# Attention and a pooled non-local block on one core: the order of tasks set anew

**Profile.** One profiled execution on the slowest core, in us unless ns is written; L12 is line 12 of the kernel. 1 busy time (PEld: TensorE's weight loads), 2 busy tenths in 40 slices (PEclk: granted clock), 3 DMA queues, 4 the chain that ended last, 5 costly groups with the idle time before them and its releaser, 6 DMA issues.

```text
span 273.7 us, 3607 instructions
## 1 busy us (share of the span) xinstructions
PE 261.5 (96%) x1178; PEld 163.4 (60%) x1178; DVE 181.3 (66%) x307; ACT 147.2 (54%) x226; POOL 178.4 (65%) x103
## 2 busy tenths in 40 slices
PE   3799999999999999999999999999999999979995
PEld 3785685656456655558644555665666665536861
DVE  3779789978397748765638956776882160475934
ACT  2547236446846574345636547333845689733472
POOL 8201823867989769864935989998899998910000
PEclk9999799999999999999999999999999999999999
DMA  6805001121000031000013001000000000000314
GB/s 215 284 18 139 0 1 38 31 61 26 1 3 20 20 79 39 0 0 4 9 30 77 2 15 24 0 4 1 0 0 3 0 0 2 0 0 2 112 44 153
DMA packets 5201, 9.97 MB, mean 36 GB/s; under 512 B 896, under 2 KB 1088, under 8 KB 5184
## 3 DMA queue, kind: packets, MB, share of 16 engines
q1 hardware_dynamic: 5040, 9.74, 12.6%
q10 hardware_dynamic: 144, 0.01, 0.0%
HBM read 3.42 MB, written 2.10 MB: 20 GB/s over the span
## 4 chain that ended last, share of the span: by engine, by line
PE 90%; DVE 6%; DMA 1%; issue 1%; ACT 0%; SPq 0%
PE ps L1088 22%; PE ps L1072 12%; PE ps L991 11%; PE ps L1073 10%; PE ps L925 8%; PE ps L926 7%; PE ps L927 7%; DVE mx L809 4%; PE ps L1002 3%; PE ps L1049 3%; PE ps L1055 3%; PE ps L936 2%; DMA xs<-x 1%; PE ps L1043 1%; DVE q L802 1%
## 5 line engine op out<-in xcount | busy, mean ns | idle before, releaser
L498 POOL TENSOR_TENSOR esum<-esum,ex 128x1024 f32<-128x1024 f32 x47 | 112.2, 2387 | 18.2 <-ACT ex L691 14.3
L809 DVE TENSOR_REDUCE mx<-ps 128x1 f32<-128x512 f32 x128 | 82.8, 682 | 36.8 <-PE ps L991 35.6
L691 ACT ACTIVATE ex<-ps 128x1024 f32<-128x1024 f32 x64 | 65.2, 1023 | 50.4 <-PE ps L1073 50.0
L1088 PE MATMUL ps<-ex,vt 128*64 128x512 f32 x256 | 61.9, 604 | 0.0
L1072 PE MATMUL ps<-qhh,khl 128*128 128x512 f32 x128 | 52.5, 411 | 0.0
L1073 PE MATMUL ps<-q,k 128*128 128x512 f32 x128 | 50.2, 392 | 0.0
L991 PE MATMUL ps<-khl,qhh 128*128 128x512 f32 (+1 forms) x128 | 48.4, 420 | 0.8 <-DVE mx L809 0.2
L991 PEld LDWEIGHTS ps<-khl,qhh 128*128 128x128 f32 (+1 forms) x128 | 23.3, 187 | 20.6 <-DVE mx L809 8.8
L1072 PEld LDWEIGHTS ps<-qhh,khl 128*128 128x128 f32 x128 | 24.0, 188 | 17.2 <-issue 9.9
L1088 PEld LDWEIGHTS ps<-ex,vt 128*64 128x64 f32 x256 | 15.9, 136 | 29.5 <-issue 26.8
L824 DVE RECIPROCAL rden<-rden 128x128 f32<-128x128 f32 x32 | 28.9, 929 | 5.5 <-ACT rden L611 5.2
(11 more groups left out here) (137 smaller groups left out, 373.4 us busy)
## 6 DMA issues: line engine op xcount, KB each, us to landing
xs<-x SPq DMA_DIRECT2D x8, 256.0 KB, 5.3
qhh<-qhh SPq DMA_DIRECT2D x16, 128.0 KB, 2.3
k<-khl SPq DMA_DIRECT2D x8, 256.0 KB, 3.6
out<-xs SPq DMA_DIRECT2D x8, 256.0 KB, 2.0
wraw<-w_all SPq DMA_DIRECT2D x1, 640.0 KB, 8.0
wraw<-w_all SPq DMA_DIRECT2D x1, 512.0 KB, 6.0
q<-stage SPq DMA_DIRECT2D x16, 2.0 KB
ww<-ww_all SPq DMA_DIRECT2D x1, 128.0 KB, 7.7
```

Of the source, the lines that this page charges most:

```text
L498: nc.gpsimd.tensor_tensor(e, a, ex[:, g % EXP_BUFS, :], ALU.add).then_inc(summed, 1)
L691: nc.scalar.activation(ex[:, g % EXP_BUFS, :], flat[:, cols(g % 2, 2 * HALF)], ACT.Exp, scale=SCALE).then_inc(exp_done, 1)
L809: nc.vector.tensor_reduce(mx[:, u % 2, j, n:n + 1], w, axis=AX.X, op=ALU.max).then_inc(freed["dve"], 1)
L1088: last = nc.tensor.matmul(ps[half(h), ACC, :], vt[:, p // 2, t, c:c + HC], ex[:, g % EXP_BUFS, cols(h)], start=(t == 0), stop=(t == TILES ...
```

**Old kernel.**

- time, median of 3 runs: 276.15 us (275.81 to 276.46)
- the profiled execution: its own time: 275.45 us
- its span in the profile: 273.7 us
- PE busy: 261.5 us (96%)
- DVE busy: 181.3 us (66%)
- POOL busy: 178.4 us (65%)
- ACT busy: 147.2 us (54%)
- chain of waits: PE 90%, DVE 6%, DMA 1%, issue 1%

**Task.**

```python
h_ = group_norm(x, gn_scale, gn_bias)
q, k, v = [conv1x1(h_, w, b).reshape(b, 4, 64, 1024) for w, b in (...)]
scores = einsum('bhcn,bhcm->bhnm', q, k) * 256 ** -0.5
out = einsum('bhnm,bhcm->bhcn', softmax(scores, -1), v)
x = x + conv1x1(out, wo, bo)

g_x = maxpool2(einsum('bchw,oc->bohw', x, g_w) + g_b)
f = einsum('bnc,bck->bnk', x, maxpool2(x))
y = einsum('bnk,bko->bno', softmax(f, -1), g_x)
x = batch_norm(einsum('bchw,oc->bohw', y, W_w) + W_b) + x
```

**Change tried.** Places of the tasks.

Only the four tables change; no task is added or dropped, and the engines' code is the same. The 23 `warm` products are split 5, 3 and 15 instead of 4, 1 and 18. In the prologue `k` (0, 0) goes ahead of `q` (0, 0) and `fold` moves in from the fill; in the fill `k` (1, 0) comes in from the loop, and `lo` of `k` (0, 1) goes out to the loop's first place. In the loop nearly every `max` and `values` has a new place. The tail is permuted slightly. Lines left out are marked by "...".

```diff
 LOOP = {
...
 2: [
-        (0, 'max', (3, 1, 0)), (1, 'recip', (0, 2)), (1, 'max', (3, 5, 0)), (2, 'values', 13), (2, 'values', 14),
-        (2, 'values', 15), (2, 'max', (3, 5, 1)), (3, 'max', (3, 3, 0)), (5, 'max', (3, 6, 1)),
-        (6, 'lo', ('q', (2, 0))), (6, 'acc', 1), (6, 'k', (2, 0)), (7, 'k', (2, 1)), (7, 'den', 1), (8, 'onorm', 0),
-        (8, 'values', 16), (8, 'values', 17), (8, 'lo', ('k', (2, 0))), (8, 'max', (3, 7, 0)), (10, 'q', (2, 1)),
-        (10, 'recip', (0, 3)), (10, 'max', (3, 7, 1)), (12, 'lo', ('q', (2, 1))), (13, 'values', 18),
-        (15, 'recip', (1, 0)), (15, 'v', (1, 0)), (17, 'lo', ('k', (2, 1))), (17, 'max', (4, 1, 0)),
-        (18, 'max', (4, 4, 1)), (19, 'shift', 3), (20, 'recip', (1, 1)), (20, 'values', 19), (20, 'values', 20),
-        (20, 'values', 21), (20, 'max', (4, 5, 0)), (20, 'max', (4, 0, 0)), (21, 'max', (4, 6, 0)),
-        (22, 'recip', (1, 2)), (22, 'max', (4, 4, 0)), (23, 'max', (4, 7, 0)),
+        (0, 'recip', (0, 2)), (1, 'max', (3, 5, 0)), (1, 'values', 10), (1, 'values', 11), (1, 'lo', ('q', (2, 0))),
+        (1, 'values', 12), (1, 'values', 13), (2, 'values', 14), (2, 'values', 15), (3, 'acc', 1),
+        (3, 'max', (3, 1, 0)), (5, 'max', (3, 1, 1)), (5, 'max', (3, 7, 0)), (5, 'k', (2, 0)), (5, 'max', (3, 6, 1)),
+        (7, 'k', (2, 1)), (7, 'lo', ('k', (2, 0))), (7, 'recip', (0, 3)), (8, 'max', (3, 7, 1)), (8, 'q', (2, 1)),
+        (9, 'lo', ('k', (2, 1))), (10, 'max', (4, 4, 0)), (12, 'den', 1), (12, 'shift', 3), (13, 'max', (4, 5, 0)),
+        (13, 'lo', ('q', (2, 1))), (15, 'recip', (1, 0)), (16, 'v', (1, 0)), (17, 'max', (4, 1, 0)), (17, 'onorm', 0),
+        (17, 'max', (4, 0, 1)), (19, 'recip', (1, 1)), (20, 'max', (4, 7, 0)), (20, 'values', 16), (20, 'values', 17),
+        (20, 'values', 18), (20, 'max', (4, 5, 1)), (22, 'max', (4, 4, 1)), (23, 'max', (4, 3, 1)),
 ],
 3: [
-        (0, 'recip', (1, 3)), (0, 'max', (4, 5, 1)), (1, 'values', 22), (1, 'values', 23), (2, 'onorm', 1),
-        (4, 'max', (4, 3, 1)), (4, 'max', (4, 0, 1)), (5, 'v', (1, 1)), (5, 'acc', 2), (5, 'max', (4, 2, 0)),
-        (5, 'max', (4, 3, 0)), (6, 'max', (4, 6, 1)), (7, 'max', (4, 2, 1)), (7, 'max', (4, 1, 1)), (7, 'values', 24),
-        (7, 'values', 25), (8, 'den', 2), (8, 'v', (1, 2)), (9, 'max', (4, 7, 1)), (12, 'max', (5, 1, 0)),
-        (13, 'max', (5, 1, 1)), (13, 'shift', 4), (14, 'recip', (2, 0)), (14, 'v', (1, 3)), (19, 'recip', (2, 1)),
-        (20, 'max', (5, 4, 1)), (20, 'max', (5, 0, 1)), (20, 'q', (3, 0)), (21, 'max', (5, 2, 0)),
-        (22, 'max', (5, 3, 1)), (23, 'acc', 3),
+        (0, 'v', (1, 1)), (0, 'max', (4, 2, 1)), (1, 'values', 19), (1, 'values', 20), (1, 'recip', (1, 2)),
+        (2, 'max', (4, 6, 0)), (2, 'max', (4, 3, 0)), (5, 'acc', 2), (5, 'max', (4, 2, 0)), (6, 'values', 21),
+        (6, 'onorm', 1), (6, 'values', 22), (6, 'values', 23), (7, 'max', (4, 6, 1)), (7, 'max', (4, 0, 0)),
+        (9, 'v', (1, 2)), (9, 'max', (4, 1, 1)), (9, 'max', (4, 7, 1)), (12, 'max', (5, 1, 1)),
+        (12, 'max', (5, 0, 1)), (13, 'shift', 4), (13, 'den', 2), (13, 'values', 24), (13, 'values', 25),
+        (13, 'values', 26), (13, 'values', 27), (13, 'values', 28), (14, 'recip', (1, 3)), (15, 'recip', (2, 0)),
+        (15, 'max', (5, 1, 0)), (16, 'v', (1, 3)), (19, 'recip', (2, 1)), (20, 'max', (5, 3, 1)),
+        (20, 'max', (5, 2, 0)), (23, 'max', (5, 6, 0)), (23, 'onorm', 2), (23, 'max', (5, 4, 1)),
 ],
...
 7: [
...
-        (18, 'out', (1, 0, 0)), (18, 'xbn', (0, 1)), (19, 'gT', (0, 1)), (19, 'out', (1, 1, 0)), (20, 'xhi', (1, 0)),
-        (20, 'xlo', (1, 0)), (20, 'phi', (1, 0)), (21, 'values', 61), (22, 'pT', (0, 0, 1)), (22, 'pT', (0, 1, 1)),
-        (23, 'den', 7), (23, 'acc', 7), (23, 'values', 62), (23, 'values', 63), (23, 'philo', (1, 0)),
+        (20, 'xhi', (1, 0)), (20, 'out', (1, 1, 0)), (22, 'xlo', (1, 0)), (22, 'phi', (1, 0)), (23, 'pT', (0, 0, 1)),
+        (23, 'pT', (0, 1, 1)), (23, 'den', 7), (23, 'philo', (1, 0)), (23, 'values', 61), (23, 'values', 62),
+        (23, 'acc', 7), (23, 'values', 63),
 ],
 }
 PROLOGUE = [
-    ('stats', 0), ('bnvar', 0), ('warm', (0, 4)), ('whi', 'k'), ('stats', 1), ('warm', (1, 1)), ('gmean', 0),
-    ('wlo', 'k'), ('whi', 'q'), ('gain', 0), ('gvar', 0), ('norm', (0, 0)), ('norm', (0, 1)), ('warm', (2, 18)),
-    ('q', (0, 0)), ('normlo', (0, 0)), ('k', (0, 0)), ('wlo', 'q'), ('k', (0, 1)), ('whi', 'v'), ('stats', 2),
-    ('normlo', (0, 1)), ('stats', 3), ('gmean', 1), ('lo', ('k', (0, 0))), ('max', (0, 2, 0)), ('max', (0, 5, 0)),
-    ('gvar', 1), ('q', (0, 1)), ('lo', ('q', (0, 0))), ('max', (0, 2, 1)), ('max', (0, 3, 0)), ('v', (0, 1)),
-    ('max', (0, 1, 1)), ('max', (0, 0, 0)), ('max', (0, 1, 0)), ('max', (0, 6, 0)), ('max', (0, 3, 1)), ('table', 0),
-    ('max', (0, 5, 1)), ('whi', 'og'), ('v', (0, 0)), ('max', (0, 7, 0)), ('max', (0, 6, 1)), ('max', (0, 4, 1)),
-    ('max', (0, 0, 1)), ('max', (0, 4, 0)), ('max', (0, 7, 1)), ('v', (0, 2)), ('shift', 0), ('v', (0, 3)),
+    ('warm', (0, 5)), ('bnvar', 0), ('whi', 'q'), ('whi', 'k'), ('warm', (1, 3)), ('stats', 0), ('stats', 1),
+    ('gmean', 0), ('gvar', 0), ('wlo', 'k'), ('gain', 0), ('norm', (0, 0)), ('norm', (0, 1)), ('warm', (2, 15)),
+    ('k', (0, 0)), ('normlo', (0, 0)), ('q', (0, 0)), ('k', (0, 1)), ('wlo', 'q'), ('normlo', (0, 1)), ('stats', 2),
+    ('stats', 3), ('whi', 'v'), ('lo', ('k', (0, 0))), ('fold', 0), ('gmean', 1), ('max', (0, 5, 0)),
+    ('max', (0, 6, 0)), ('q', (0, 1)), ('gvar', 1), ('max', (0, 3, 0)), ('max', (0, 6, 1)), ('max', (0, 0, 0)),
+    ('lo', ('q', (0, 0))), ('v', (0, 1)), ('max', (0, 3, 1)), ('max', (0, 2, 1)), ('max', (0, 1, 0)),
+    ('max', (0, 4, 1)), ('max', (0, 1, 1)), ('whi', 'og'), ('v', (0, 0)), ('max', (0, 0, 1)), ('table', 0),
+    ('max', (0, 4, 0)), ('max', (0, 5, 1)), ('max', (0, 2, 0)), ('max', (0, 7, 0)), ('max', (0, 7, 1)), ('v', (0, 2)),
+    ('shift', 0), ('v', (0, 3)),
 ]
 FILL = [
-    ('lo', ('k', (0, 1))), ('lo', ('q', (0, 1))), ('q', (1, 0)), ('gain', 1), ('fold', 0), ('lo', ('q', (1, 0))),
+    ('gain', 1), ('q', (1, 0)), ('k', (1, 0)), ('lo', ('q', (0, 1))),
 ]
 TAIL = [
-    ('recip', (7, 0)), ('recip', (7, 1)), ('recip', (7, 2)), ('recip', (7, 3)), ('g', (1, 0)), ('onorm', 7),
-    ('osplit', 7), ('gpool', (1, 0)), ('osplitlo', 7), ('y', (0, 0)), ('xhi', (1, 1)), ('out', (1, 0, 1)),
...
+    ('recip', (7, 0)), ('osplit', 7), ('recip', (7, 1)), ('recip', (7, 2)), ('g', (1, 0)), ('y', (0, 0)),
+    ('recip', (7, 3)), ('onorm', 7), ('gpool', (1, 0)), ('osplitlo', 7), ('out', (1, 1, 1)), ('out', (1, 0, 1)),
...
 ]
```

More of the change, by code:

```diff
@@ L66 @@
     0: [
[L67 to L75, removed]
-    ],
-    1: [
[L78 to L85, removed]
-    ],
@@ L107 @@
-    4: [
[L108 to L117, removed]
-    ],
@@ L119 @@
-    5: [
[L120 to L130, removed]
-    ],
@@ L132 @@
-    6: [
[L133 to L140, removed]
-    ],
@@ L142 @@
-    7: [
[L143 to L146, removed]
-        (13, 'osplit', 6), (13, 'osplitlo', 6), (14, 'values', 58), (14, 'values', 59), (15, 'probs', (0, 2)),
-        (15, 'pT', (0, 0, 0)), (16, 'probs', (0, 3)), (16, 'pT', (0, 1, 0)), (17, 'values', 60),
-        (18, 'out', (1, 0, 0)), (18, 'xbn', (0, 1)), (19, 'gT', (0, 1)), (19, 'out', (1, 1, 0)), (20, 'xhi', (1, 0)),
-        (20, 'xlo', (1, 0)), (20, 'phi', (1, 0)), (21, 'values', 61), (22, 'pT', (0, 0, 1)), (22, 'pT', (0, 1, 1)),
-        (23, 'den', 7), (23, 'acc', 7), (23, 'values', 62), (23, 'values', 63), (23, 'philo', (1, 0)),
+        (0, 'lo', ('k', (0, 1))), (2, 'lo', ('q', (1, 0))), (2, 'max', (1, 6, 1)), (3, 'max', (1, 4, 1)),
@@ new lines @@
+        (4, 'max', (1, 0, 1)), (6, 'max', (1, 2, 0)), (7, 'lo', ('k', (1, 0))), (8, 'max', (1, 0, 0)),
+        (10, 'max', (1, 7, 0)), (11, 'values', 0), (11, 'max', (1, 1, 0)), (11, 'max', (1, 6, 0)),
+        (12, 'max', (1, 5, 1)), (12, 'max', (1, 4, 0)), (12, 'k', (1, 1)), (12, 'bn', 0), (14, 'max', (1, 5, 0)),
+        (14, 'max', (1, 2, 1)), (14, 'lo', ('k', (1, 1))), (14, 'values', 1), (14, 'values', 2),
+        (15, 'max', (1, 1, 1)), (15, 'max', (1, 3, 0)), (15, 'values', 3), (15, 'values', 4), (15, 'max', (1, 3, 1)),
@@ new lines @@
+        (16, 'max', (1, 7, 1)), (17, 'max', (2, 2, 0)), (19, 'shift', 1), (19, 'max', (2, 3, 0)), (19, 'q', (1, 1)),
+        (19, 'max', (2, 0, 1)), (19, 'max', (2, 4, 1)), (21, 'values', 5), (22, 'lo', ('q', (1, 1))),
+        (23, 'max', (2, 2, 1)),
+    ],
+    1: [
+        (0, 'max', (2, 6, 0)), (1, 'max', (2, 4, 0)), (2, 'norm', (1, 0)), (3, 'max', (2, 5, 0)),
+        (3, 'max', (2, 5, 1)), (3, 'acc', 0), (3, 'values', 6), (3, 'values', 7), (3, 'max', (2, 6, 1)),
+        (3, 'den', 0), (4, 'max', (2, 0, 0)), (4, 'max', (2, 7, 0)), (6, 'max', (2, 3, 1)), (7, 'max', (2, 1, 1)),
+        (7, 'normlo', (1, 0)), (7, 'recip', (0, 0)), (8, 'max', (2, 1, 0)), (9, 'max', (2, 7, 1)),
```

(49 more changed lines are left out.)

**Estimate beforehand.** The prediction took TensorE to bound the kernel, busy without a wait from first scores to last. Its terms summed as 276.15 - 0.8 - 0.7 - 0.5 - 0.3 + 0.5 = 274.3 us, range 272.3 to 276.3 us.

**Effect.** Faster: a run takes 1.4% less time than it did.

| | kernel before | new kernel |
|---|---|---|
| the first three runs of before, on record with the prediction | 276.15 us (275.81 to 276.46) | |
| first comparison, 6 runs each, median | 275.92 us (273.63 to 276.46) | 271.75 us (270.98 to 272.58) |
| ratio, 95% interval | | 0.986 (0.982 to 0.990) |
| the profiled execution: time, span | 275.45, 273.7 us | 272.10, 270.3 us |
| repetition (below), 27 and 10 runs, median | 275.74 us | 272.33 us |

What follows compares the result with a forecast made beforehand.

Steps and rivals of the forecast that it cites:

- the dip goes: Prologue: TensorE's half clock at one v projection, up to 1.6 us, vanishes with an even chance; counted as 0.7 us gained.
- five maxima in a row: Prologue: the new order still has these ahead of the v projection, so only an even chance of losing the half clock.
- All other terms together: Front 0.8 us, values' groups 0.5 us and tail 0.3 us gained, less 0.5 us for new short waits.
- Dummies: Front: six fewer instructions before the first projection end about 1.1 us earlier; 0.8 us counted, as VectorE paces the maxima.
- ScalarE's new order of the weights: Front: making q's high parts first delays the chain to the first product by perhaps 0.5 us.
- Values in larger groups and the tail: Some 33 groups become 30, saving 0.5 us; the tail's last denominator ahead of three values' steps covers a wait, 0.3 us.
- new waits: Short TensorE waits for VectorE's bank releases or GpSimd's sums take back perhaps 0.5 us.
- The strongest way to the other side: Units 4 to 6: denominators wait for GpSimd, clustered maxima for banks, 3 us, half clock stays: 277.2 us; slower given 0.13.

Runs made afterwards that it cites:

- repetition (below): The new kernel run once more, unchanged, 10 runs beside 27 of the kernel before: 272.33 us against 275.74 us, ratio 0.990 (0.986 to 0.993).

**Why the prediction was wrong in size, and what the time came from.**

The forecast was faster, 274.3 us (272.3 to 276.3 us); the new kernel took 271.75 us, 4.2 us under the 275.92 us measured beside it. The direction was right, and the forecast gain of 1.85 us was less than half of the measured one.

**The main cause is the clock of TensorE in the prologue, and it was under-priced.** In 27 of 58 later runs of the old kernel the mean granted clock was 0.994 and the median 276.06 us; in the other 31 it was 1.0 and 273.95 us. The upper cluster so costs 2.1 us. This row has the busy time of the engines from PE to POOL and then the granted clock (0.58) of the old kernel's profile, at 1.2 GHz instead of 2.4 GHz for most of 28 to 32 us:

```profile
28.00:32.00 4.00, 4.00 (x16) 3.12 (x16) 2.31 (x5) 0.87 (x2) 3.58 (x3) 0.58 0.00 0
```

Ahead of it TensorE had made six row-maximum products in some 3 us, paced by VectorE; behind it one projection's twelve products took 0.21 us each from start to start instead of 0.12 us, and VectorE waited 1.69 us. That is 1.2 us of the 2.1 us; the rest may be a later rise of the clock among the dummies in the same executions, which is argued and not shown. (In the two profiles with the dip the dummies turned from 0.21 to 0.11 us at 14.2 and 15.1 us and the first projection started at 15.67 and 15.88 us; in the one profile of the old order without it, with fold moved, at 13.5 and 15.36 us.) With the prologue's new order (of maxima, projections, statistics and weights' parts) put alone into the old kernel, the dummies left as they were, none of 12 runs had that clock, the median was 273.63 us and the ratio 0.9945 (0.991 to 0.9975), 1.5 us. The prediction gave an even chance that the dip goes, and 0.7 us for it: one v projection at half rate, 1.6 us at most. That was the mis-sized term: 0.7 us stood for what costs 2.1 us and went in all 12 runs. Its 1.6 us also came from durations that overlap (0.13 us an instruction); from start to start the twelve lose 1.1 us, but the whole is more than this one projection. It also reasoned that five maxima in a row would still stand ahead of the projection. They do, but in all six profiles of the new order that stretch kept a clock of 1.00. The guard is not complete: with the whole new front in the old kernel 2 of 12 runs, 274.35 and 275.26 us, had a mean clock of 0.994 (as had faster ones, see the last section), and the new kernel had one run of 16 at 274.3 us. Which feature of the order matters was not tried. A candidate is the length of the stretch of maxima between two v projections: it was 3.1 and 3.0 us in the two profiles with the dip, and 2.3 to 2.5 us in the seven without. The Trainium skill ("TensorE: Matmul & The Clock Gate", section "A second HAM failure mode: psum-queue depth-cycling") says that TensorE's micro-idles between groups of products make the gate swing between its two rates; the one fall and rise seen here is in keeping with it: PE was busy for 3.58 of 4.00 us among maxima that VectorE paced, from 24 to 28 us, and the granted clock was 0.58 in the next 4 us.

**All other terms together brought somewhat more than forecast.** They were to bring 1.1 us (0.8, 0.5 and 0.3 us, less 0.5 us). Between the old kernel's runs at clock 1.0 (273.95 us) and the new kernel it was 1.6 us by the later median (272.33 us) and 2.2 us by the first (271.75 us).

**The base was one of two levels.** The prediction took 276.15 us as the time of the kernel before and its profile as typical. Both were of the upper cluster. Against all 58 later runs (median 274.68 us) the new kernel's later median of 272.33 us is 2.35 us lower and the ratio is 0.990 (0.986 to 0.993). One slice at 7 tenths in one profile is no proof that every execution has it. The same program's dummies show how executions differ: the new kernel's third group of 30 instructions took 6.16 us in one profile and 5.22 us in another, since the clock rose at another moment (instructions took 0.21 us from start to start until 14 us in the one, and 0.11 us already from 9 to 10 us in the other). The Trainium skill ("TensorE: Matmul & The Clock Gate", Part 1) says that the point at which the clock rises differs between runs of one kernel; the two durations agree.

**Dummies: the size was right, the working was not.** It was said that six fewer dummy instructions end 1.1 us earlier, that ScalarE's new order of the weights delays the first operands by 0.5 us, and that 0.8 us reach the maxima. In the two profiles the first projection moved by 0.64 us (15.67 to 15.03 us), because in the new one 23 of the 30 instructions took the 0.21 us of half clock, where the old one, whose mean is 0.18 us, had 22 of 36 at that rate. The delay didn't come: VectorE's first split of weights started at 9.46 us instead of 9.37 us and its next step at 10.07 us instead of 10.08 us. And k (0, 0), now first, needs an operand that is ready at 12.52 + 1.41 = 13.93 us, where q (0, 0) needed one of 14.54 us. Timed, the new kernel with the old split of dummies took 273.14 us against 272.33 us: 0.8 us (0.1 to 1.4 us by the spread of the runs), the size that was forecast. Part of it may be that three dummies instead of one in the second group let the clock rise before the third, as in the profile with 5.22 us; that is not shown.

**Fold and k (1, 0): not priced, and fold came out as nothing.** Fold's twelve small products, 1.26 us, moved from right before the first scores into the prologue. Alone in the old kernel this gave a ratio of 1.000 (0.996 to 1.0035): the scores then waited 0.56 us for VectorE's low part of q. Four of its 12 runs took 276.4 to 278.9 us, at clocks of 0.969 to 0.988, which is not explained. The sum left the move out and lost nothing by it. The projection k (1, 0), 1.4 us, went from the loop to in front of it; it was not moved alone.

**Values in larger groups and the tail: slightly under-priced.** Between the first and the last scores the traces have 32 groups of four or more such instructions before and 29 after, and one more behind the last scores in either (the prediction had 33 and 30). With loop and tail alone exchanged, the time fell by 0.4% (0.996, 0.992 to 0.9995), 1.1 us, and the part from the first scores to the end went from 233.6 to 232.3 us. The forecast for values and tail together was 0.8 us, less 0.5 us for new waits, so 0.3 us. The tail's step of values, put back, cost 0.7 us in the trace and can't be seen in the medians. The other 0.6 us of the 1.3 us fall to grouping and to the maxima's places together; part of what larger groups saved was given back in waits for VectorE, of which the trace names 0.2 us, a denominator's product behind k's low part.

**The strongest way to the other side didn't come.** Denominators a step earlier were to wait for GpSimd's sums. No wait of TensorE on them shows; GpSimd's share is 66% after 65%. The price of 277.2 us given for it also doesn't follow from its terms, which add up to 277.55 us (276.15 - 0.8 - 0.5 - 0.3 + 3).

The shares of the later difference of about 2.8 us (0.990) add up roughly: order of the prologue 1.5 us, dummies 0.8 us, loop and tail 1.1 us, less 0.6 us that isn't assigned and lies within these intervals. They are not cleanly additive: the whole new front in the old kernel gave a ratio of 0.9945 (0.991 to 0.998), no more than its order alone.

**What to carry to other kernels.**

Before pricing a change from one profile, look at the spread of the times and at the mean clock of each run: two clusters mean that one profile and a median of three tell only which of them you met. A stretch in which another engine paces TensorE costs twice when the clock falls behind it; another order of the same tasks can remove it, for a sum that no count of instructions shows. Small tasks that seem to sit bare on the path may only cover a wait of the next task: move one alone before you count on it.

**What the runs showed of the hardware.**

The old kernel had a mean clock of 0.994 in 27 of 58 executions and 1.0 in the others, with no time between 274.8 and 275.7 us. That the loss lies in the prologue in all 27 is read from two profiles with the old prologue, both at 0.994. The new kernel has half-clock stretches too (six of ten runs at 0.992 to 0.994; with its front alone in the old kernel six of twelve, four of them at 272.1 to 272.6 us, among the fastest), but the one that was profiled fell into 10 to 14 us, among dummies, with a granted clock of 0.57 there, and cost nothing that could be seen: that run was the fastest of its ten, 271.3 us. In the profile that reads 1.00 from 10 to 14 us the dummies took 0.21 us from start to start there, as slow as at half clock. So a mean clock below 1 says little of the time without the place of the dip, and a granted clock of 1.00 ahead of the first rise does not mean full speed; the start-to-start time of like instructions does.
